# Four more down-weight tiles rounded early, the up result taken unscaled from PSUM, and 16-bit integers in the rounding

## The chip, the cores and the metric

The kernel runs as one program on the 8 NeuronCores of a Trainium2 chip. Each core takes half of one of the four sequences (1024 tokens) and reads all weights; the cores exchange nothing. The metric is the device time of the slowest core, as the median over runs of the same kernel.

## What is computed

The input x has shape (4, 2048, 2048). It is normalised, and the layer returns x + attention(xn) + ffn(xn). The change is in the feed-forward part:

```
def _quant_weight(w):
    scale = clip(mean(abs(w)), 1e-5, None)
    return clip(round(w / scale), -1, 1) * scale
def _quant_act(x):
    scale = 127 / clip(max(abs(x), axis=-1), 1e-5, None)
    return clip(round(x * scale), -128, 127) / scale
def bitlinear(x, w):
    return einsum('btc,oc->bto', _quant_act(x), _quant_weight(w))
h = bitlinear(x, w_gate_up)          # 2048 -> 2 x 8192
a, b = split(h, 2, axis=-1)
h = silu(a) * b
return bitlinear(h, w_down)          # 8192 -> 2048
```

So both weight matrices become -1, 0 or 1 times one scale for the whole matrix, which is the mean absolute value of all of it, and activations become integers with one scale for each token.

## The kernel before

Features lie along the 128 partitions and the core's 1024 tokens (`TL`) along the free axis. The attention stages come first; they end in a spill of the attention output (`att_spill`). While they run, the gate and up weights are read once to get their mean (`ppv`). Two stages are of interest here.

**Gate and up.** The loop runs over `NF` = 64 blocks f of 128 hidden features. Weights arrive in tiles of 128x2048 float32 (1 MB), two for a block: tile 2f (gate) and 2f+1 (up). The SP queue loads them into four buffers (`wgu_f`), each as soon as the first rounding operation on that buffer has run. VectorE's `ternary` multiplies by the inverse scale and writes an integer (L1375, `wgu_i`), which rounds, and then clips to -1..1 and writes bf16 (L1380, `wgut`, four buffers), two blocks ahead of use. TensorE (L1340) makes 32 matmuls of 512 columns into `pg`, then 32 into `pu`, two PSUM tiles each. VectorE multiplies the gate result by the token scale `r1rep` (L1412), ScalarE applies silu (L1354), VectorE multiplies the up result by `r1rep` (L1421, `ust`) and then by the silu result (L1431, `hst`). ScalarE takes the absolute value (L1356) and VectorE keeps the maximum `mxh` (L1398). Queue POOL spills h to memory (L1306), except for the last `NRES` = 4 blocks, which stay in `hres`. Each engine runs its instructions in the order written, and waits on semaphores.

In the same loop the down weights are read once to get their mean: up to block 47, POOL loads four tiles in three blocks (L1303) and ScalarE sums their absolute values (L1361). The scale is known after block `FS` = 50. In blocks 51 to 62 VectorE then rounds one down tile in each block into `wd_e`, in fp8 (`early`, L1389 and L1392): `NE` = 12 tiles. POOL loads them two blocks ahead (L1296).

**Down.** First the maximum becomes the token scale: eight transposes (L1515), two reductions, small operations on `sx2col`, a broadcast through TensorE (L1519) and a copy to `sx2rep`. Then comes the first down group. The 64 h tiles are taken in the order `f_order` (the four in `hres` first), numbered n. POOL loads them back through four buffers `hq` (L1490), VectorE multiplies by `sx2rep` and writes int16 (L1601, `hqi`, two buffers), ScalarE casts to bf16 into its place in `k2` (L1560), and TensorE makes eight matmuls (L1531), so that four output tiles grow side by side in all eight PSUM banks. Weight tile n//4 is used by four successive n; tiles 0 to 11 come from `wd_e`, and tiles 12 to 15 are rounded in this group, in front of n = 45, 49, 53 and 57 (L1568, L1573). The last twelve tiles of `k2` lie in the space of the weight tiles in `wd_e` that are no longer used.

After the group VectorE computes `r2rep` (L1603, L1605), rounds two more weight tiles and evicts four output tiles (`evict`: L1613, L1619, L1623), each with a residual and an attention tile that POOL loads. Then the other twelve output tiles follow (L1546), with four weight tiles each, loaded by SP (L1240) and rounded three buffers ahead.

Of the kernel before, what the change touches and what calls it, by code (L numbers as in the profile page):

```python
# [8 lines left out]
F32 = mybir.dt.float32  # L9
BF16 = mybir.dt.bfloat16  # L10
F8 = mybir.dt.float8e4
I32 = mybir.dt.int32
# [6 lines left out]
TL = 1024  # L19
# [134 lines left out]
def _program(nc, es, dram, out, k1_spill, att_spill, h_spill):  # L154
# [1070 lines left out]
    NE = 12  # L1225
# [4 lines left out]
    wd_e = _sb(es, nc, "wd_e", [128, NE * 2048], F8)  # L1230
    s_wdf = [sem(f"s_wdf{i}") for i in range(3)]
# [22 lines left out]
    wgu_i = _sb(ph8, nc, "wgu_i", [128, 2048], I32)  # L1254
    wgu_t = [_sb(ph8, nc, f"wgut{i}", [128, 2048], BF16) for i in range(NWT)]
    r1rep = _sb(ph8, nc, "r1rep", [128, TL])
# [3 lines left out]
    u_st = _sb(ph8, nc, "ust", [128, TL])  # L1260
# [7 lines left out]
    def h_tile(f):  # L1268
# [6 lines left out]
    s_ga_, s_silu, s_ub, s_h, s_hm = (sem("s_gsc"), sem("s_silu"), sem("s_usc"),  # L1275
                                      sem("s_h"), sem("s_hm"))
    with nc.Block() as block:
# [11 lines left out]
        def _(g):  # L1289
# [9 lines left out]
            for f in range(F0):  # L1299
# [8 lines left out]
                if FS - 1 <= f:  # L1308
                    early_load(f - FS + 1)
            for n in range(F0 - FS + 1, NE):  # L1310
                early_load(n)
# [4 lines left out]
        def _(t):  # L1316
# [6 lines left out]
            for f in range(NF):  # L1323
                if f == FS + 1:
                    t.wait_ge(s_ub, f - 1)
# [3 lines left out]
                for up in range(2):  # L1329
# [4 lines left out]
                    if f >= 2:  # L1334
                        t.wait_ge((s_ga_, s_ub)[up], f - 1)
                    elif k == 3:
                        t.wait_ge(s_rc, 1)
# [27 lines left out]
        def _(v):  # L1365
# [42 lines left out]
            for f in range(NF):  # L1408
# [7 lines left out]
                if f:  # L1416
                    maximum(f - 1)
                v.wait_ge(s_mm, 2 * f + 2)
                if f:
                    v.wait_ge(s_h, f)  # L1420
                v.tensor_tensor(u_st[:], pu[f % 2][:], r1rep[:],  # L1421
                                op=ALU.mult).then_inc(s_ub, 1)
                if f + 2 < NF:
                    ternary(2 * f + 5)
                if FS < f <= FS + NE:
                    early(f - FS - 1)
                v.wait_ge(s_silu, f + 1)
                v.wait_ge(s_ub, f + 1)
                if NHS <= f < F0:
                    v.wait_ge(s_sh[f % NHS], 16 * (f // NHS))  # L1430
                v.tensor_tensor(h_tile(f), u_st[:], s_st_[f % 2][:],  # L1431
                                op=ALU.mult).then_inc(s_h, 1)
# [14 lines left out]
    NK2 = NF - 2 * NRES - NE  # L1447
# [3 lines left out]
    for n, f in enumerate(f_order):  # L1451
        i, j = n - NK2, n - (NF - NE)
# [9 lines left out]
    r2rep = _sb(ph9, nc, "r2rep", [128, TL])  # L1462
    wd_f.append(_sb(ph9, nc, "wdf2", [128, 2048]))
    wd_i = _sb(ph9, nc, "wd_i", [128, 2048], I32)
    wd_t = [_sb(ph9, nc, f"wdt{i}", [128, 2048], BF16) for i in range(NDT)]

    diag2 = [r2rep[:, 128 * j:128 * (j + 1)] for j in range(QT)]
# [9 lines left out]
    with nc.Block() as block:  # L1477
# [75 lines left out]
        def _(a):  # L1553
            a.wait_ge(s_rp2, 1)
            a.copy(sx2rep[:], pd[1][:]).then_inc(s_rc2, 1)  # L1555
            for n, f in enumerate(f_order):
                a.wait_ge(s_hr, n + 1)
                if n >= NF - NE:
                    a.wait_ge(s_dm, n - (NF - NE) + 1)
# [94 lines left out]
```

## Time and profile before

| | us |
|---|---|
| median of 3 runs | 2387.46 (2385.91 to 2387.81) |
| profiled execution | 2392.03 |
| its span, slowest core | 2390.5 (cores 2366.7 to 2390.5) |
| TensorE matmuls busy | 1986.4 (83%) |
| VectorE busy | 1581.7 (66%) |
| ScalarE busy | 726.2 (30%) |
| GpSimd busy | 219.4 (9%) |
| granted TensorE clock, mean of this core | 0.923 |

The span is the time from the first to the last instruction on the slowest core. PE is TensorE, PEld its weight load, DVE is VectorE, ACT is ScalarE, POOL is GpSimd, and SP issues DMAs only. L with a number is a line of the kernel. In the rows below, `out<-in` names the tile written and the tiles read, and `<-` behind an idle time names what ended it. In this execution the gate and up stage takes TensorE from 993.2 to 1878 us, and the down stage from there to the end.

### The profile page before, as it was taken

To read this page: it belongs to the slowest core of one execution; us is meant where nothing else is said; L and a number is where in the kernel's file an instruction comes from. 1 tells how busy PE (TensorE), PEld (TensorE's weight loads), DVE (VectorE), ACT (ScalarE), POOL (GpSimd) and SP (SyncE) were. 2 spreads that over 40 slices of the span, in tenths; PEclk is the share of its full clock that TensorE was granted. 3 is DMA by queue.
4 is the path that set the end of the run, shared out by engine and by line. 5 is a ranking of instruction groups with operands and counts; after the bars stand their busy time and mean duration, and the time that the engine had idled before them with its cause. 6 is when DMAs were issued, how large, how long until landed. Compare 5 with 4: busy or idle time off the path is not lost. (4 is left out here: it accounts for less than half of the span.)

```text
span 2390.5 us, 31703 instructions; the slowest of 8 cores (2366.7 to 2390.5 us)
## 1 busy us (share of the span) xinstructions
PE 1986.4 (83%) x11720; PEld 1102.2 (46%) x11804; DVE 1581.7 (66%) x1607; ACT 726.2 (30%) x851; POOL 219.4 (9%) x340
## 2 busy tenths in 40 slices
PE   1355263797787999699999999999999796899997
PEld 1243242686676854344444444444444342344443
DVE  6787587575766736766676676676788567644552
ACT  3442243454454521133332332333111353000000
POOL 0000000000000000010110111110111021111110
PEclk9687675898999999899999999999999899999999
DMA  8889963899989879988888888888676387754551
GB/s 220 266 278 270 220 144 112 213 214 213 217 200 233 203 222 333 333 276 305 284 299 288 296 290 290 292 278 295 240 263 219 130 281 280 271 186 185 193 216 53
DMA packets 94041, 573.98 MB, mean 240 GB/s; under 512 B 11202, under 2 KB 11458, under 8 KB 37186
## 3 DMA queue, kind: packets, MB, share of 16 engines
q1 hardware_dynamic: 46546, 327.61, 39.6%
q0 software_dynamic: 46192, 240.15, 36.5%
q10 hardware_dynamic: 1152, 4.19, 0.4%
q8 instruction: 96, 1.57, 0.3%
q14 instruction: 55, 0.45, 0.1%
HBM read 579.25 MB, written 48.23 MB: 262 GB/s over the span
## 5 line engine op out<-in xcount | busy, mean ns | idle before, releaser
L1340 PE MATMUL pg<-k1r,wgut 128*128 128x512 bf16 x2048 | 452.9, 379 | 0.0
L1340 PE MATMUL pu<-k1r,wgut 128*128 128x512 bf16 x2048 | 452.5, 379 | 0.0
L200 DVE TENSOR_REDUCE ppcol<-ppv 128x1 f32<-128x2048 f32 x128 | 290.4, 2280 | 92.4 <-DMA ppv<-wgu 92.4
L887 PE MATMUL pw<-wob,wg_b 128*128 128x256 bf16 x2048 | 264.4, 286 | 59.7 <-DMA wg_b<-wgt 41.3
L1340 PEld LDWEIGHTS pg<-k1r,wgut 128*128 128x128 bf16 x2048 | 200.5, 98 | 241.5 <-issue 0.6
L1340 PEld LDWEIGHTS pu<-k1r,wgut 128*128 128x128 bf16 x2048 | 200.4, 98 | 241.6
L887 PEld LDWEIGHTS pw<-wob,wg_b 128*128 128x128 bf16 x2048 | 203.6, 102 | 93.7 <-issue 63.7
L1546 PE MATMUL pd<-k,wdt 128*128 128x512 bf16 x1036 | 232.4, 383 | 16.9 <-DVE hq L1619 11.0
L1356 ACT ACTIVATE gst<-hst 128x1024 f32<-128x1024 f32 x60 | 63.4, 1057 | 562.9 <-DVE hst L1431 562.9
L1380 DVE TENSOR_SCALAR wgut<-wgu_i 128x2048 bf16<-128x2048 int32 x128 | 157.1, 1228 | 22.5 <-DVE wgu_i L1375 22.0
L1546 PEld LDWEIGHTS pd<-k,wdt 128*128 128x128 bf16 x1056 | 104.0, 99 | 143.4 <-issue 21.1
L304 PE MATMUL tp<-identb,xntm 128*128 128x128 bf16 x256 | 30.2, 307 | 161.8 <-ACT xnT L375 91.1
L1375 DVE TENSOR_SCALAR wgu_i<-wguf,swcol 128x2048 int32<-128x2048 f32 x128 | 163.5, 1277 | 0.3
L1421 DVE TENSOR_TENSOR ust<-pu,r1rep 128x1024 f32<-128x1024 f32 x64 | 78.4, 1225 | 121.8 <-PE pu L1340 121.8
L1412 DVE TENSOR_TENSOR gst<-pg,r1rep 128x1024 f32<-128x1024 f32 x64 | 78.3, 1224 | 100.3 <-PE pg L1340 100.3
L1573 DVE TENSOR_SCALAR wdt<-wd_i 128x2048 bf16<-128x2048 int32 x52 | 63.8, 1228 | 93.9 <-PE pd L1546 89.9
L1361 ACT ACTIVATE wd_dump<-wdf 128x2048 bf16<-128x2048 f32 x64 | 121.5, 1898 | 2.6 <-DMA wdf<-wd 1.2
L1182 PE MATMUL pa<-qT,wcb 128*128 128x512 bf16 x501 | 109.9, 379 | 1.5 <-PEq L818 1.0
L989 ACT CAST wcb<-pw 128x256 bf16<-128x256 f32 x128 | 46.8, 365 | 190.9 <-PE pw L887 190.9
L304 PEld LDWEIGHTS tp<-identb,xntm 128*128 128x128 bf16 x256 | 25.1, 140 | 168.5 <-issue 167.2
L1601 DVE TENSOR_TENSOR hqi<-hq,sx2rep 128x1024 int16<-128x1024 f32 x60 | 73.0, 1224 | 36.5 <-DMA hq<-h_spill 33.4
L1306 POOL DMA_DIRECT2D h_spill<-hst x60 | 33.0, 550 | 683.1 <-DVE hst L1431 667.2
(224 smaller groups left out, 2343.5 us busy)
## 6 DMA issues: line engine op xcount, KB each, us to landing
ppv<-wgu SPq DMA_DIRECT2D x128, 1024.0 KB, 9.4
wguf<-wgu SPq DMA_DIRECT2D x128, 1024.0 KB, 7.4
wdf<-wd POOLq DMA_DIRECT2D x76, 1024.0 KB, 8.8
wdf<-wd SPq DMA_DIRECT2D x52, 1024.0 KB, 8.1
wob<-wo POOLq DMA_DIRECT2D x32, 1024.0 KB, 12.2
h_spill<-hst POOLq DMA_DIRECT2D x60, 512.0 KB, 4.2
hq<-h_spill POOLq DMA_DIRECT2D x60, 512.0 KB, 5.8
xt<-x_tm POOLq DMA_DIRECT2D x16, 1024.0 KB, 8.4
```

What stands on the lines that cost most here:

```text
L200: v.reduce_sum(ppcol[:, n:n + 1], pp_v[n % NPV][:], axis=AX.X, apply_absolute_value=True).then_inc(s_ppv, 1)
L887: mm = t.matmul(pw[k % 2][:, 0:256], wg_b[ft][:, 128 * i:128 * (i + 1)], wo_b[un % 2][:, 256 * i:256 * (i + 1)], start=i == 0, stop=i == 15)
L1182: mm = t.matmul(pa[cc % 2][:, 512 * th:512 * (th + 1)], wcb[f][:, 128 * cc:128 * (cc + 1)], qT3[:, f, 512 * th:512 * (th + 1)], start=f == ...
L1340: mm = t.matmul(heads(bank[:, 512 * th:512 * (th + 1)], 4), wgu_t[k % NWT][:, 128 * c:128 * (c + 1)], k1r4[:, 4 * th:4 * (th + 1), c, :], ...
L1361: a.activation(wd_dump[:], wd_s[k % NDS][:], AF.Abs, accum_out=ppcol[:, NSUM + k:NSUM + k + 1]).then_inc(s_wda, 1)
L1375: v.tensor_scalar(wgu_i[:], wgu_f[k % NWF][:], swcol[:, 1:2], None, ALU.mult).then_inc(s_wr, 1)
L1380: v.tensor_scalar(wgu_t[k % NWT][:], wgu_i[:], -1.0, 1.0, ALU.max, ALU.min).then_inc(s_wq, 1)
L1412: v.tensor_tensor(g_st[f % 2][:], pg[f % 2][:], r1rep[:], op=ALU.mult).then_inc(s_ga_, 1)
L1421: v.tensor_tensor(u_st[:], pu[f % 2][:], r1rep[:], op=ALU.mult).then_inc(s_ub, 1)
L1546: mm = t.matmul(pd[cc % 4][:, 512 * th:512 * (th + 1)], wd_t[k % NDT][:, 128 * fl:128 * (fl + 1)], k2[f][:, 512 * th:512 * (th + 1)], star ...
L1573: v.tensor_scalar(wd_t[k % NDT][:], wd_i[:], -1.0, 1.0, ALU.max, ALU.min).then_inc(s_dq, 1)
L1601: v.tensor_tensor(hq_i[n % 2][:], h_in, sx2rep[:], op=ALU.mult).then_inc(s_hr, 1)
```

## The change

- `NE` goes from 12 to 16, so all weight tiles of the first down group are rounded in the gate and up stage. They are spread over the same blocks 51 to 62, four in three blocks (`early_tiles`), and POOL's loads follow the same rule, two blocks ahead.
- VectorE takes the up result from PSUM and multiplies it by the silu result alone. h is thus kept without the factor `r1rep`; that factor goes into the maximum (`mxh_g` times `r1col`), into `sx2col` and into `r2rep`. The multiplication now waits for silu, for the spill three blocks ago and for the absolute value of that block.
- The integers between the two rounding operations (`wgu_i`, `wd_i`) are 16-bit instead of 32-bit.
- `r1rep` lives to the end, and r2rep is computed in its place. `k2` keeps fifteen tiles in `wd_e` (`NOV`) instead of twelve, so the last one, n = 63, waits for weight tile 14 to be finished.

```diff
-    NE = 12
+    NE = 16
...
-    wgu_i = _sb(ph8, nc, "wgu_i", [128, 2048], I32)
+    wgu_i = _sb(ph8, nc, "wgu_i", [128, 2048], mybir.dt.int16)
...
+    def early_tiles(f):
+        return range(max(0, min(NE, 4 * (f - FS - 1) // 3)),
+                     max(0, min(NE, 4 * (f - FS) // 3)))
...
-                if FS - 1 <= f:
-                    early_load(f - FS + 1)
-            for n in range(F0 - FS + 1, NE):
-                early_load(n)
+                for n in early_tiles(f + 2):
+                    early_load(n)
+            for f in range(F0, NF):
+                for n in early_tiles(f + 2):
+                    early_load(n)
...
-                        t.wait_ge((s_ga_, s_ub)[up], f - 1)
+                        t.wait_ge((s_ga_, s_h)[up], f - 1)
...
+                v.wait_ge(s_silu, f + 1)
                 v.wait_ge(s_mm, 2 * f + 2)
-                if f:
-                    v.wait_ge(s_h, f)
-                v.tensor_tensor(u_st[:], pu[f % 2][:], r1rep[:],
-                                op=ALU.mult).then_inc(s_ub, 1)
+                if NHS <= f < F0:
+                    v.wait_ge(s_sh[f % NHS], 16 * (f // NHS))
+                    v.wait_ge(s_abs, f - NHS + 1)
+                v.tensor_tensor(h_tile(f), pu[f % 2][:], s_st_[f % 2][:],
+                                op=ALU.mult).then_inc(s_h, 1)
                 if f + 2 < NF:
                     ternary(2 * f + 5)
-                if FS < f <= FS + NE:
-                    early(f - FS - 1)
-                v.wait_ge(s_silu, f + 1)
-                v.wait_ge(s_ub, f + 1)
-                if NHS <= f < F0:
-                    v.wait_ge(s_sh[f % NHS], 16 * (f // NHS))
-                v.tensor_tensor(h_tile(f), u_st[:], s_st_[f % 2][:],
-                                op=ALU.mult).then_inc(s_h, 1)
+                for n in early_tiles(f):
+                    early(n)
...
-    NK2 = NF - 2 * NRES - NE
+    NOV = NE - 1
+    NK2 = NF - 2 * NRES - NOV
...
-    r2rep = _sb(ph9, nc, "r2rep", [128, TL])
+    r2rep = r1rep
...
-    wd_i = _sb(ph9, nc, "wd_i", [128, 2048], I32)
+    wd_i = _sb(ph9, nc, "wd_i", [128, 2048], mybir.dt.int16)
...
-                if n >= NF - NE:
-                    a.wait_ge(s_dm, n - (NF - NE) + 1)
+                if n >= NF - NOV:
+                    a.wait_ge(s_dm, n - (NF - NOV) + 1)
...
+            mv.inc(v.tensor_tensor(mxh_g[:], mxh_g[:], r1col[:], op=ALU.mult))
+            v.wait_ge(s_mv, mv.n)
...
-            mv.inc(v.tensor_scalar(sx2col[:], sx2col[:], 127.0, None, ALU.mult))
+            mv.inc(v.scalar_tensor_tensor(sx2col[:], sx2col[:], 127.0, r1col[:],
+                                          ALU.mult, ALU.mult))
...
-            v.reciprocal(r2rep[:], sx2rep[:]).then_inc(s_r2, 1)
+            v.wait_ge(s_hr, NF)
+            v.reciprocal(sx2rep[:], sx2rep[:]).then_inc(s_r2, 1)
             v.wait_ge(s_r2, 1)
-            v.tensor_scalar(r2rep[:], r2rep[:], swcol[:, 2:3], None,
-                            ALU.mult).then_inc(s_r2, 1)
+            v.scalar_tensor_tensor(r2rep[:], sx2rep[:], swcol[:, 2:3], r1rep[:],
+                                   ALU.mult, ALU.mult).then_inc(s_r2, 1)
```

## Rows read from the trace of the kernel before

**Rows 1.** The page: the chain of waits that ended last, span share by line.
```profile
PE pd L1546 13%; DMA hq<-h_spill 3%; DVE hqi L1601 1%; DMA hqi<-att_spill 0%; DVE r2rep L1603 0%; DVE wd_i L1568 0%; DVE hq L1619 0%; PE pd L1519 0%; DVE hq L1623 0%; DVE wdt L1573 0%; DVE hq L1613 0%; ACT k L1560 0%; PE pd L1515 0%; DVE r2rep L1590 0%; ACT L1555 0%
```

**Rows 2.** Stretches: us, then busy us (and instructions) of PE, PEld, DVE, ACT, POOL; clock, DMA, GB/s.
```profile
1100.00:1600.00 500.00, 500.00 (x2319) 226.68 (x2317) 346.54 (x291) 167.01 (x169) 53.13 (x84) 1.00 0.83 292
1688.00:1876.00 188.00, 188.00 (x874) 85.43 (x873) 153.80 (x136) 29.64 (x28) 21.62 (x23) 1.00 0.64 227
1976.00:2024.10 48.10, 35.75 (x158) 15.08 (x160) 36.23 (x28) 20.34 (x20) 11.24 (x20) 1.00 0.80 283
2080.00:2375.00 295.00, 293.58 (x1341) 133.61 (x1366) 136.47 (x111) 0.00 (x0) 31.56 (x28) 1.00 0.48 181
```

**Rows 3.** Timeline of PE around the first output tiles: start, us, what [idle before].
```profile
2035.14 15.66 PE L1546 MATMUL pd<-k,wdt 128*128 128x512 bf16 x63 [11.03 <-DVE hq L1619]
2055.59 4.65 PE L1546 MATMUL pd<-k,wdt 128*128 128x512 bf16 x13 [4.79 <-DVE wdt L1573]
```

**Rows 4.** Timeline of PE and DVE in the first down group.
```profile
1898.25 77.86 PE L1531 MATMUL pd<-k,wd_e 128*128 128x512 bf16 x344 [5.37 <-ACT k L1560]
...
1915.51 3.77 DVE L1601 TENSOR_TENSOR hqi<-hq,sx2rep 128x1024 int16<-128x1024 f32 x3 [2.43 <-DMA hq<-h_spill]
...
1974.12 1.23 DVE L1601 TENSOR_TENSOR hqi<-hq,sx2rep 128x1024 int16<-128x1024 f32 x1 [1.41 <-DMA hq<-h_spill]
...
2018.35 1.23 DVE L1601 TENSOR_TENSOR hqi<-hq,sx2rep 128x1024 int16<-128x1024 f32 x1 [0.57 <-DMA hq<-h_spill]
```

**Rows 5.** Groups by shape: count, busy us, mean ns, idle before.
```profile
L1568 DVE TENSOR_SCALAR wd_i<-wdf,swcol 128x2048 int32<-128x2048 f32 x52 | 66.8, 1284 | 4.4 <-DVE wdt L1573 0.5 <-DVE r2rep L1605 0.2
L1573 DVE TENSOR_SCALAR wdt<-wd_i 128x2048 bf16<-128x2048 int32 x52 | 63.8, 1228 | 93.9 <-PE pd L1546 89.9 <-DVE wd_i L1568 3.7
L1605 DVE TENSOR_SCALAR r2rep<-r2rep,swcol 128x1024 f32<-128x1024 f32 x1 | 0.8, 753 | 0.1
...
L492 DVE TENSOR_SCALAR k1i<-xnf,sx_g 128x2048 int16<-128x2048 f32 x8 | 10.3, 1287 | 1.3 <-DVE sx_g L488 1.2
L1075 DVE TENSOR_TENSOR p_sw<-p_sw,tri_s 128x1024 bf16<-128x1024 bf16 x32 | 21.9, 684 | 26.3 <-ACT p_sw L976 26.3
L200 DVE TENSOR_REDUCE ppcol<-ppv 128x1 f32<-128x2048 f32 x128 | 290.4, 2280 | 92.4 <-DMA ppv<-wgu 92.4
```

**Rows 6.** DMA issues at 1910 to 1970, then at 1975 to 2018 us.
```profile
hq<-h_spill POOLq DMA_DIRECT2D x33, 512.0 KB, 5.5
...
hq<-h_spill POOLq DMA_DIRECT2D x16, 512.0 KB, 7.1
wdf<-wd SPq DMA_DIRECT2D x4, 1024.0 KB, 8.2
```

**Rows 7.** Pieces of the chain in the first down group and after it: start, us.
```profile
1975.88 8.72 DMA hq<-h_spill
2014.52 3.66 DMA hq<-h_spill
2041.58 7.42 DMA hqi<-att_spill
```

**Rows 8.** Timeline of the gate and up stage's end.
```profile
1826.93 1.29 DVE L1389 TENSOR_SCALAR wgu_i<-wdf,swcol 128x2048 int32<-128x2048 f32 x1 [0.18 <-DVE wgut L1380]
1830.60 1.22 DVE L1412 TENSOR_TENSOR gst<-pg,r1rep 128x1024 f32<-128x1024 f32 x1
1836.75 1.23 DVE L1421 TENSOR_TENSOR ust<-pu,r1rep 128x1024 f32<-128x1024 f32 x1 [1.20 <-PE pu L1340]
1844.42 1.22 DVE L1412 TENSOR_TENSOR gst<-pg,r1rep 128x1024 f32<-128x1024 f32 x1
...
1878.19 1.23 DVE L1421 TENSOR_TENSOR ust<-pu,r1rep 128x1024 f32<-128x1024 f32 x1 [4.55 <-PE pu L1340]
1879.52 1.23 DVE L1431 TENSOR_TENSOR hres<-ust,sst 128x1024 f32<-128x1024 f32 x1
1886.45 0.17 DVE L1583 TENSOR_SCALAR sx2col<-mxh_g 128x8 f32<-128x8 f32 x1
```

More of the change, by code:

```diff
@@ L1230, in _program @@
     wd_e = _sb(es, nc, "wd_e", [128, NE * 2048], F8)
+    r1rep = _sb(es, nc, "r1rep", [128, TL])
     s_wdf = [sem(f"s_wdf{i}") for i in range(3)]
@@ L1253, in _program @@
     wd_dump = _sb(ph8, nc, "wd_dump", [128, 2048], BF16)
-    wgu_i = _sb(ph8, nc, "wgu_i", [128, 2048], I32)
+    wgu_i = _sb(ph8, nc, "wgu_i", [128, 2048], mybir.dt.int16)
     wgu_t = [_sb(ph8, nc, f"wgut{i}", [128, 2048], BF16) for i in range(NWT)]
-    r1rep = _sb(ph8, nc, "r1rep", [128, TL])
     diag = [_sb(ph8, nc, f"diag{j}", [128, 128]) for j in range(QT)]
@@ L1259, in _program @@
     s_st_ = [_sb(ph8, nc, f"sst{i}", [128, TL]) for i in range(2)]
-    u_st = _sb(ph8, nc, "ust", [128, TL])
     h_st = [_sb(ph8, nc, f"hst{i}", [128, TL]) for i in range(NHS)]
@@ L1274, in _program @@
     s_abs = sem("s_abs")
-    s_ga_, s_silu, s_ub, s_h, s_hm = (sem("s_gsc"), sem("s_silu"), sem("s_usc"),
-                                      sem("s_h"), sem("s_hm"))
+    s_ga_, s_silu, s_h, s_hm = sem("s_gsc"), sem("s_silu"), sem("s_h"), sem("s_hm")
+    def early_tiles(f):
+        return range(max(0, min(NE, 4 * (f - FS - 1) // 3)),
+                     max(0, min(NE, 4 * (f - FS) // 3)))
     with nc.Block() as block:
@@ L1324, in _ @@
                 if f == FS + 1:
-                    t.wait_ge(s_ub, f - 1)
+                    t.wait_ge(s_h, f - 1)
                     t.wait_ge(s_mv, 4)
@@ L1451, in _program @@
     for n, f in enumerate(f_order):
-        i, j = n - NK2, n - (NF - NE)
+        i, j = n - NK2, n - (NF - NOV)
         if j >= 0:
@@ L1461, in _program @@
     sx2rep = _sb(ph9, nc, "sx2rep", [128, TL])
-    r2rep = _sb(ph9, nc, "r2rep", [128, TL])
+    r2rep = r1rep
     wd_f.append(_sb(ph9, nc, "wdf2", [128, 2048]))
-    wd_i = _sb(ph9, nc, "wd_i", [128, 2048], I32)
+    wd_i = _sb(ph9, nc, "wd_i", [128, 2048], mybir.dt.int16)
     wd_t = [_sb(ph9, nc, f"wdt{i}", [128, 2048], BF16) for i in range(NDT)]
-    diag2 = [r2rep[:, 128 * j:128 * (j + 1)] for j in range(QT)]
+    diag2 = [wd_t[NDT - 1][:].bitcast(F32)[:, 128 * j:128 * (j + 1)] for j in range(QT)]
     xres, ores, atres = hq[0:2], hq[2:4], hq_i
```

## The prediction

> **What bounds the kernel now.** I read the chain of waits first [rows 1]: of what ended last, TensorE's down matmuls (L1546) hold 13% of the span and the loads `hq<-h_spill` 3%, some 70 us of waiting for data ahead of them. Then the stretches by engine [rows 2]. In the gate and up stage TensorE is busy without a gap (500.00 of 500 us, granted clock 1.00, which is the 2.4 GHz level), while VectorE is busy 69% and, in the last 188 us where the early roundings sit, 82%. So what VectorE saves in that stage is worth nothing except before TensorE starts and after it ends. In the last 295 us TensorE has hardly a gap either (293.58 busy). What is left is between: in 1976.0 to 2024.1 it is busy 35.75 of 48.10 us; then it stands 11.03 us until the first output tile is evicted, and 4.79 us until a weight tile is rounded [rows 3]. These three places and the tail of the gate and up stage are where the edits can be felt.
>
> What sets the pace of the first down group: h comes back from memory through four buffers, VectorE quantizes a tile (`hqi`), ScalarE casts it, TensorE uses it. Counting `hqi` in the trace (n = 0 to 63), n=12 starts at 1915.51, n=44 at 1974.12 and n=63 at 2018.35 [rows 4]. That is 58.61 / 32 = 1.83 us a tile up to n=44 and 44.23 / 19 = 2.33 us after it. TensorE needs less: a step of the gate and up stage is 64 matmuls of the same shape in 13.82 us (1830.60 to 1844.42) [rows 8], 0.216 each, so the eight of one h tile are 1.73 us. Exactly at n=45 the first of the four roundings of weight tiles 12 to 15 stands in VectorE's order.
>
> **The change, part by part.** The sum is made on the profiled execution: span 2390.5 us, time 2392.0, 1.5 outside the span; the median of the runs is 2387.46, 4.6 below, and I subtract the same gain from it.
>
> (a) *Four roundings out of the first down group.* Each is 1.28 + 1.23 us of VectorE [rows 5], and each frees a buffer that SP refills with 1 MB. That traffic is felt: `hq` loads land in a median of 5.5 us in 1910 to 1970 and 7.1 us in 1975 to 2018, where four 1 MB loads (8.2 us each) run beside them [rows 6]; the chain has one of 8.72 us [rows 7]. With four buffers a turn is landing, 0.5 us of issue and 1.24 us of `hqi`: (5.5+0.5+1.24)/4 = 1.81, which is the measured 1.83. After the change neither the roundings nor their refills are there, so I run the last 19 tiles at 1.83: 34.8 us instead of 44.2, **9.4 us** less. The ends: nothing, if the loads stay as slow as they are (below); and 18 us if every load landed in the 3.66 us of the last one [rows 7], since (3.66+0.5+1.24)/4 = 1.35 a tile. I take the rate of the stretch just before, the same work. TensorE does not limit this: begun at 1898.25 [rows 4], 64 tiles of 1.73 end at 2009.0, and n=63's `hqi` would start at 2008.9, with 1.2 + 1.1 us to its operand. The new wait of the last casts (k2 of n=63 lies where weight tile 14 was, so group 14, n=56 to 59, must be finished) asks for TensorE past n=59, which is 1898.25 + 60 x 1.73 = 2002.1, or about 2005 if it trails its operands; the cast is due at 2010.2. Covered by some 5 us. Behind that cast only the reciprocal and POOL's residual loads are queued; if the cover went, they would slip by as much as it falls short.
>
> (b) *The same roundings in the gate and up stage.* A step is 13.82 us, and VectorE is idle 1.20 us of it with one early tile in it [rows 8], so 12.6 us of work. The change takes the up scaling out (1.15 start to start) and shortens the second rounding of two tiles; a step with two early tiles (4 of the 12) adds 1.29 + 1.23 and two waits of 0.18 for VectorE's own result [rows 8], 2.9. That is 12.6 - 1.15 - 1.08 + 2.9 = 13.3 us, under 13.82 even there, and 10.4 in the other eight. Cost zero, hidden behind TensorE; if the second rounding did not shorten at all it would be 14.4 in the double steps and 11.5 in the single ones, and weights rounded a step ahead absorb 0.6. Memory: three steps need 6 + 4 + 1.5 = 11.5 MB, and the earlier steps already do exactly that (four down tiles for the sum of absolute values in three steps) at 292 GB/s with TensorE full [rows 2]. POOL waits inside a pair of loads for VectorE's previous early rounding, which holds back the spill of the next h by part of a step; there are three h buffers, so two steps of slack. The same SP loads for tiles 16 and 17 still follow the last two early roundings.
>
> (c) *Up result without the token scale.* In place of two operations (`ust`, which reads PSUM, and `hres`, which reads SBUF, 1.23 us each) [rows 8] there is one that reads PSUM and the silu tile, again 1.23. Inside the stage this is covered as in (b). The new wait for silu delays no one: silu has its input half a step earlier, and what queues behind is a rounding due a step later. At the end it counts: h of the last step starts 1.33 us after `ust` [rows 8], and the absolute value, the maximum and the transposes follow it. **-1.3 us**. Added in the head of the down stage: one 128x8 product, 0.17 [rows 8] + 0.1 of wait, **+0.3**. Bounds: it cannot save more than 1.33, and if the new read were twice as long it would still be +1.2 - 1.3, about nothing.
>
> (d) *16-bit integers.* float32 to int16 costs what it costs to int32 (1287 ns for the same shape at L492 against 1284 at L1568) [rows 5]. int16 to bf16 isn't in the trace. From above: 1.23, as int32. From below: bf16 tensor by tensor takes 0.68 (L1075) where float32 takes 1.23, so two narrow values go where one did; the same halving gives about 0.69. Still higher, 2.28, is the one-element rate (L200). I take 0.69, as every operand is then 16 bits wide; -0.54 per weight tile. The early tiles are written as fp8, for which I leave 1.23. The Trainium skill ("VectorE: DVE Perf Modes", What auto-detection actually checks) agrees in kind: four elements a cycle need every tensor 16-bit and both ends in SBUF; its table has 693 ns for 2048, and by it the fp8 form stays at two a cycle. No row of before shows either.
> It is felt in two places. Between `hqi` n=63 and the first L1546 matmul VectorE does the reciprocal, the product for r2rep, two roundings, an add and an eviction, 2018.35 to 2035.14: -1.08, then +0.47 since the product with r1rep is a two-tensor operation (1.23 against the 0.75 of L1605) and +0.1 for the wait before it: **-0.5**. The residual load issued 3 us after n=63 lands in 6 to 8, in time. Then the 4.79 us gap ends with one rounding: **-0.5**. The 7.42 us load in front of it [rows 7] stays.
>
> Sum: -9.4 - 1.3 + 0.3 - 0.5 - 0.5 = **-11.4**: span 2379.1, profiled time 2380.6; on the median 2387.46 - 11.4 = **2376.0 us**. What is late next: the same `hq` loads at 1.83 against 1.74, and the eviction gap of 11 us, which the change keeps.
>
> **Rivals.** *A: the loads are slow by themselves.* The last third of h comes in 7 to 9 us whatever runs beside it; then VectorE's idle time swallows the roundings and (a) is nothing: 2387.46 - 2.0 = 2385.5, no change. For it: VectorE stands idle before `hqi` there too. Against: the slow landings begin with the first refill, and n=45 follows the rounding directly. *B, slower: the int16 source drops the second rounding to one element a cycle*, 2.28 us (L200's rate). Over three steps (single, single, double) VectorE has 24.9 + 10d us for 41.5, d being the second rounding (7.8 in a step without it, and 1.6 more for the second early tile), so it decides from d = 1.65. At 2.28 it is 47.7: 6.3 us over, four times, 25 us, less about 10 of lookahead, so TensorE loses 15; the two places of (d) lose 1.6 each more than forecast; 2376.0 + 15 + 4.7 = 2395.7. For it: no row with an int16 source on VectorE. Against: every float32 and int32 form of this operation runs at two a cycle, and the narrow ones are never slower. *C: the ring gets faster than before n=44*, because a turn without roundings also stays even: 1.6 a tile gives 13.8 for (a) and 2371.6. *D: double steps do make TensorE wait*, 1 us in each of four, or the int16 form brings nothing: 2377.6 to 2381.
>
> **How the numbers follow.** Forecast 0.76 (own range 2373 to 2379), A 0.07, B 0.04, C 0.06, D 0.07. Range 2370 to 2384: below it half of C's lower end is given up, above it A and B. No change means within 0.2%, 4.8 us, about what these runs can tell apart; faster is below 2382.7: forecast, C and D, 0.89; same 0.07; slower 0.04.
>
> **What would show it.** `hqi` n=44 to 63 in 35 us, landings of `hq` near 5.5 to the end, TensorE idle between the first L1531 matmul and its last under 5 us instead of 12; `wgut` near 0.69 and `wd_e` near 1.23; TensorE without a gap in the gate and up stage; first `hres` of the down stage about 1.0 us sooner after TensorE's last up matmul. Wrong if `hqi` keeps 2.3 us a tile with no roundings between, or if L1340 shows idle time in its last 190 us.

## The result, and the profile after

The changed kernel was first measured at 0.9964 of the kernel before (95% interval 0.9947 to 0.9980), which is 8.6 us less than 2387.3; its median is 2378.43 us. All ratios and medians behind the prediction are of undisturbed executions alone, since in five of the nine executions of this batch one die ran at a lower clock. Two later measurements of the same kernel gave 0.9934 (0.9922 to 0.9947) and 0.9932 (0.9911 to 0.9952), with medians of 2373.25 and 2371.12 us. Faster, by 9 to 16 us; 11.4 were forecast.

The page of the changed kernel, the chain of waits by line, answers [rows 1]; the lines are now numbered as in the changed kernel, where L1604 writes `hqi` and L1607 is the reciprocal:

```profile
PE pd L1546 13%; DMA hq<-h_spill 3%; DVE hqi L1604 1%; DMA hqi<-att_spill 0%; DVE sx2rep L1607 0%; DVE hq L1623 0%; ACT k L1560 0%; DVE wd_i L1568 0%; PE pd L1519 0%; DVE hq L1627 0%; DVE hq L1617 0%; PE pd L1515 0%; DVE wdt L1593 0%; DVE wdt L1573 0%; DVE r1rep L1609 0%
```

The same two lines lead it. What moved is seen in the stretches (columns as in [rows 2]; this core is some microseconds earlier in the program, and the third row is the last part of its first down group):

```profile
1083.00:1583.00 500.00, 500.00 (x2319) 226.67 (x2317) 265.66 (x253) 168.65 (x168) 60.86 (x84) 1.00 0.94 292
1678.00:1866.00 188.00, 188.00 (x874) 85.38 (x873) 135.67 (x130) 28.61 (x27) 23.02 (x27) 1.00 0.76 247
1961.00:2008.00 47.00, 44.88 (x208) 19.96 (x205) 33.42 (x24) 24.54 (x24) 12.53 (x24) 1.00 0.74 248
```

TensorE is still busy all of the gate and up stage, with VectorE at 53% where it was 69%, and at 72% in the part with the early tiles where it was 82%. In the last part of the first down group TensorE is busy 44.88 of 47.00 us, where [rows 2] had 35.75 of 48.10. The 2.12 us that are missing lie behind the group's last matmul, which ends at 2005.88: inside the group this core's TensorE has no idle time at all. As a mean of the eight cores it is idle 0.6 us in the group, where it was 10.8. The gaps of [rows 3] are still there, in the timeline of PE:

```profile
1892.26 73.75 PE L1531 MATMUL pd<-k,wd_e 128*128 128x512 bf16 x328 [4.99 <-ACT k L1560]
...
2017.08 15.81 PE L1546 MATMUL pd<-k,wdt 128*128 128x512 bf16 x64 [11.19 <-DVE hq L1623]
2037.77 4.00 PE L1546 MATMUL pd<-k,wdt 128*128 128x512 bf16 x10 [4.89 <-DVE wdt L1573]
```

The groups by shape show what became of the operations of [rows 5] and [rows 8]:

```profile
L1383 DVE TENSOR_SCALAR wgut<-wgu_i 128x2048 bf16<-128x2048 int16 x127 | 88.2, 694 | 22.7 <-DVE wgu_i L1378 22.4
L1568 DVE TENSOR_SCALAR wd_i<-wdf,swcol 128x2048 int16<-128x2048 f32 x48 | 61.7, 1285 | 6.9 <-DMA wdf<-wd 3.0 <-DVE r1rep L1609 0.2
L1395 DVE TENSOR_SCALAR wd_e<-wgu_i 128x2048 fp8e4<-128x2048 int16 x16 | 19.6, 1227 | 1.7
L1426 DVE TENSOR_TENSOR hst<-pu,sst 128x1024 f32<-128x1024 f32 x60 | 73.5, 1225 | 150.3 <-PE pu L1343 150.3
L1609 DVE SCALAR_TENSOR_TENSOR r1rep<-sx2rep,swcol,r1rep 128x1024 f32<-128x1024 f32 x1 | 1.3, 1285 | 0.1
```

A clip from int16 to bf16 takes 694 ns where it took 1228 from int32 [rows 5], the one that writes fp8 1227 as before, and the product that reads PSUM 1225.

To compare whole kernels I cut every core's trace at the same instructions. These are means over the eight cores, in us, worked out from first and last starts; "head" runs from TensorE's last matmul start in the gate and up stage to the first `hqi`, "gap" from the last `hqi` to the first matmul of the fifth output tile, "rest" from there to the last matmul.

| kernel | gate and up | head | first to last `hqi` | gap | rest | sum |
|---|---|---|---|---|---|---|
| before | 884.5 | 17.7 | 122.5 | 16.9 | 339.7 | 1381.2 |
| changed | 884.7 | 16.6 | 111.7 | 16.3 | 338.9 | 1368.1 |
| changed, second time | 884.5 | 16.6 | 111.7 | 16.3 | 338.4 | 1367.4 |
| changed, third time | 884.5 | 16.6 | 110.5 | 16.3 | 338.3 | 1366.1 |
| 12 early tiles | 884.7 | 16.6 | 122.2 | 16.6 | 338.5 | 1378.6 |
| refills only | 884.3 | 16.4 | 123.1 | 16.3 | 338.5 | 1378.5 |
| roundings only | 884.4 | 16.5 | 112.8 | 16.4 | 337.8 | 1367.9 |
| early tiles alone | 884.5 | 17.6 | 112.1 | 15.7 | 338.8 | 1368.7 |
| overload | 884.6 | 24.9 | 112.1 | 16.3 | 338.5 | 1376.3 |
| refills held, kernel before | 884.4 | 17.6 | 117.4 | 17.6 | 341.7 | 1378.6 |
| six buffers | 884.5 | 16.5 | 96.5 | 24.9 | 338.6 | 1361.0 |
| six buffers and the rest | 884.6 | 16.6 | 96.7 | 20.8 | 331.3 | 1349.9 |

So of 13.1 us between the first two rows 10.8 lie in the first down group, 1.1 in the head, 0.6 in the gap and 0.8 in the rest. Ahead of the first gate matmul the instructions are the same, but a core gets there anywhere between 964 and 994 us in these traces, and the metric takes the slowest of eight: that is more than the spread of any stage behind it. A figure that depends less on the slowest core is the mean of the eight cores' spans, taken over the same executions as the ratios: it is 15.6 and 14.1 us below that of the kernel before in the two later measurements.

The last matmul start is followed by 15.7 to 16.0 us of work on every core of every kernel of the table but the last, which has 16.8. The table's sum leaves this out.

### The profile page after: what moved, and what is told of

It reads as the page before. It is cut to its first block and busy times, and to the rows that moved or that the text cites. A ratio compares the mean times of both kernels' runs of the same rounds, so it can differ in the third digit from the quotient of the medians.

```text
span 2372.7 us, 31655 instructions; the slowest of 8 cores (2352.9 to 2372.7 us)
## 1 busy us (share of the span) xinstructions
PE 1988.7 (84%) x11804; PEld 1102.2 (46%) x11804; DVE 1417.8 (60%) x1544; ACT 728.9 (31%) x851; POOL 226.5 (10%) x344
## 5 line engine op out<-in xcount | busy, mean ns | idle before, releaser
L1546 PE MATMUL pd<-k,wdt 128*128 128x512 bf16 x984 | 218.2, 383 | 16.1 <-DVE hq L1623 11.2
L1415 DVE TENSOR_TENSOR gst<-pg,r1rep 128x1024 f32<-128x1024 f32 x64 | 78.4, 1224 | 188.4 <-PE pg L1343 188.4
L1378 DVE TENSOR_SCALAR wgu_i<-wguf,swcol 128x2048 int16<-128x2048 f32 x128 | 163.4, 1277 | 0.3
L1426 DVE TENSOR_TENSOR hst<-pu,sst 128x1024 f32<-128x1024 f32 x60 | 73.5, 1225 | 150.3 <-PE pu L1343 150.3
L1546 PEld LDWEIGHTS pd<-k,wdt 128*128 128x128 bf16 x984 | 96.9, 99 | 135.3 <-issue 21.6
L1357 ACT ACTIVATE sst<-gst 128x1024 f32<-128x1024 f32 x64 | 67.8, 1060 | 232.8 <-DVE gst L1415 232.6
L1308 POOL DMA_DIRECT2D h_spill<-hst x60 | 46.7, 778 | 594.2 <-DVE hst L1426 578.5
L1383 DVE TENSOR_SCALAR wgut<-wgu_i 128x2048 bf16<-128x2048 int16 x128 | 88.9, 694 | 22.8 <-DVE wgu_i L1378 22.4
L1573 DVE TENSOR_SCALAR wdt<-wd_i 128x2048 bf16<-128x2048 int16 x48 | 33.3, 694 | 108.3 <-PE pd L1546 105.6
```

The costliest lines, as they stand in the source:

```text
L1357: a.activation(s_st_[f % 2][:], g_st[f % 2][:], AF.Silu).then_inc(s_silu, 1)
L1378: v.tensor_scalar(wgu_i[:], wgu_f[k % NWF][:], swcol[:, 1:2], None, ALU.mult).then_inc(s_wr, 1)
L1383: v.tensor_scalar(wgu_t[k % NWT][:], wgu_i[:], -1.0, 1.0, ALU.max, ALU.min).then_inc(s_wq, 1)
L1415: v.tensor_tensor(g_st[f % 2][:], pg[f % 2][:], r1rep[:], op=ALU.mult).then_inc(s_ga_, 1)
L1426: v.tensor_tensor(h_tile(f), pu[f % 2][:], s_st_[f % 2][:], op=ALU.mult).then_inc(s_h, 1)
L1546: mm = t.matmul(pd[cc % 4][:, 512 * th:512 * (th + 1)], wd_t[k % NDT][:, 128 * fl:128 * (fl + 1)], k2[f][:, 512 * th:512 * (th + 1)], star ...
```

## The experiments

**The changed kernel again.**

> The changed kernel again, unaltered. Theory (the forecast's sum, as the first profile bears it out): 9 to 13 us less than the kernel before on every core, made up of about 1.0 in the head of the down stage, 9 to 12 in the first down group (first to last hqi 111 us instead of 123) and 0.5 before the first output tile. Rival: the first profile fell on a lucky execution, and the first down group takes 115 us or more in this one. The ratio to the kernel before should lie at 0.995 to 0.9965.

Measured: 0.9934, 2373.25 us. First to last `hqi` 111.7, head 16.6, all as in the first trace. The ratio lies below the expected 0.995 to 0.9965, so this expectation missed on the time and held on the stages.

**12 early tiles instead of 16**, the other two edits kept.

```diff
-    NE = 16
+    NE = 12
```

> The changed kernel with 12 early tiles instead of 16: four roundings and their refills are back in the first down group, the unscaled up result and the 16-bit integers stay. If the four tiles carry the gain, as forecast, first to last hqi is again 119 to 122 us (each rounding 2.0 us instead of 2.5), the time is 8 to 10 us above the changed kernel, and only about 2 us below the kernel before. Rival A of the forecast (the loads are slow by themselves in the last third): first to last hqi within 2 us of the changed kernel, hq landings alike, time alike.

Measured: 0.9985 (0.9971 to 0.9999), 2386.52 us. The group is at 122.2, as long as in the kernel before, although each rounding in it is 0.54 us shorter. The `hq` loads of its last part land late again (DMA issues at 1965 to 2010 us, columns as in [rows 6]), and VectorE stands still behind them:

```profile
hq<-h_spill POOLq DMA_DIRECT2D x20, 512.0 KB, 7.0
wdf<-wd SPq DMA_DIRECT2D x4, 1024.0 KB, 7.9
...
1992.61 1.22 DVE L1604 TENSOR_TENSOR hqi<-hq,sx2rep 128x1024 int16<-128x1024 f32 x1 [2.60 <-DMA hq<-h_spill]
1993.75 1.28 DVE L1568 TENSOR_SCALAR wd_i<-wdf,swcol 128x2048 int16<-128x2048 f32 x1
2002.83 1.22 DVE L1604 TENSOR_TENSOR hqi<-hq,sx2rep 128x1024 int16<-128x1024 f32 x1 [3.35 <-DMA hq<-h_spill]
```

The other two edits bring the remaining 3.6 us (0.0015 of 2387; the interval allows 0.2 to 6.9, and the stages show 2.6). The stages put this kernel 10.5 us above the changed one; by the ratios it is 5 to 13, where 8 to 10 were expected. That four roundings of 2.0 us cost as much as four of 2.5 spoke against VectorE's time as the cause; the next two runs take it apart.

**Refills only.** Four extra loads of 1 MB in the group, no roundings.

```diff
+                if m == NDF:
+                    s.wait_ge(s_wdf[2], 16)
+                    for i in range(4):
+                        s.wait_ge(s_hr, 45 + 4 * i)
+                        if i:
+                            s.wait_ge(s_dum, 16 * i)
+                        s.dma_start(out=wd_f[2][:], in_=dram["wd"][128 * wd_order[NE + 2]:128 * (wd_order[NE + 2] + 1), :]
+                                    ).then_inc(s_dum, 16)
```

> The changed kernel with four extra loads of 1 MB in the first down group (the same weight tile again and again into the third weight buffer, started when n = 45, 49, 53 and 57 minus one are quantized) and no roundings there. It tells the two halves of what was taken out of the group. Theory now, from the run with 12 early tiles, where roundings 0.5 us shorter each left first to last hqi as long as before: the refills' traffic slows the h loads and that is nearly all, so first to last hqi is 119 to 122 us and the time 7 to 10 us above the changed kernel. Rival, the forecast's other reading (VectorE's time in the ring): 113 us or less, and the time within 2 us.

Measured: 0.9981 (0.9966 to 0.9997), 2384.46 us. The group is at 123.1: all of the kernel before's loss with no rounding in it. The h loads issued at 1965 to 2010 us, then the timeline of PE with the waits that the traffic makes:

```profile
hq<-h_spill POOLq DMA_DIRECT2D x19, 512.0 KB, 7.5
...
1982.17 4.90 PE L1540 MATMUL pd<-hres,wd_e 128*128 128x512 bf16 x16 [3.93 <-ACT hres L1569]
1995.70 8.42 PE L1540 MATMUL pd<-wd_e 128*128 128x512 bf16 x32 [3.44 <-ACT wd_e L1569]
2005.13 7.07 PE L1540 MATMUL pd<-wd_e 128*128 128x512 bf16 x32 [1.02 <-ACT wd_e L1569]
```

**Roundings only.** The same four places, each with a rounding of weight tile 0 whose result isn't used, and no load.

```diff
+                if n in (45, 49, 53, 57):
+                    i = (n - 45) // 4
...
+                    v.tensor_scalar(wd_i[:], wd_f[0][:], swcol[:, 3:4], None,
+                                    ALU.mult).then_inc(s_dum, 1)
...
+                    v.tensor_scalar(wd_t[0][:], wd_i[:], -1.0, 1.0, ALU.max,
+                                    ALU.min).then_inc(s_dum, 1)
```

> The changed kernel with four extra roundings in front of n = 45, 49, 53 and 57 (2.0 us of VectorE each, result unused), and no load with them. If the traffic is nearly all, VectorE's waiting for h loads (26 us in the group) swallows most of the 8 us: first to last hqi 112 to 114 us. If VectorE's time in the ring of four buffers counts, each 2.0 us is added in full: 118 to 120 us, and the time 7 to 8 us above the changed kernel.

Measured: 0.9943 (0.9924 to 0.9961), 2375.89 us. The group is at 112.8, 1.1 us more for 8 us of added work; on seven of the eight cores it is 110.3 to 113.9, on one 117.1. The loads land as quickly as in the changed kernel, with as much of VectorE's time taken as with 12 early tiles (DMA issues at 1965 to 2010 us):

```profile
hq<-h_spill POOLq DMA_DIRECT2D x18, 512.0 KB, 5.3
```

Taken one at a time, then, the refills bring back all of the 10.8 us and the roundings little; how the two share it when both are there is taken up behind the run with the refills held. Even with the roundings in it, VectorE waits 24.6 us for h loads in this group. As a mean of the eight cores its idle time before `hqi` is 33.2 us here and 40.0 in the changed kernel: the roundings fill 6.8 us of waiting with 8 us of work. Its waits for h loads in 1890 to 2050 us (total, times, longest):

```profile
DVE hqi L1613 <- DMA hq<-h_spill: 24.6, 27, 2.2
```

**Early tiles alone.** 16 early tiles, but 32-bit integers and the scaled up result in the gate and up stage.

```diff
-    wgu_i = _sb(ph8, nc, "wgu_i", [128, 2048], mybir.dt.int16)
+    wgu_i = _sb(ph8, nc, "wgu_i", [128, 2048], I32)
+    u_st = _sb(ph8, nc, "ust", [128, TL])
...
+                v.tensor_tensor(u_st[:], pu[f % 2][:], r1rep[:],
+                                op=ALU.mult).then_inc(s_ub, 1)
```

> The 16 early tiles kept, the other two edits undone where VectorE is busiest: in the gate and up stage 32-bit integers and the up result scaled from PSUM as before (the down stage keeps 16-bit integers). VectorE then has 12.6 us of work in a step with one early tile and 15.5 in one with two, 40.7 in three steps of 41.4. If only the mean counts, TensorE has no gap in the stage and the time is 1 us above the changed kernel (the tail's 1.3 back, 0.3 of the head saved). If a double step alone decides (15.5 against 13.8), TensorE waits some 1.5 us in each of four, 6 us in all, and the time is 7 us above the changed kernel: then the other two edits were what made room for the first.

Measured: 0.9958 (0.9943 to 0.9974), 2377.18 us. Stretch of the end of the gate and up stage:

```profile
1660.00:1855.00 195.00, 195.00 (x906) 88.58 (x905) 168.34 (x148) 31.18 (x31) 24.18 (x28) 1.00 0.73 247
```

TensorE has no gap with VectorE at 86%: three steps together count, not the double one. The head is back at 17.6, the group stays at 112.1, and the stages sum to 0.6 us above the changed kernel. The times lie 0.0024 apart, 5.7 us, with intervals that overlap by 0.0004; no stage from the first gate matmul on shows that difference, so I read it as the draw ahead of them, which is argued and not shown. (The mean of the eight cores' spans is 2366.0 us here, and 2364.5, 2361.1 and 2362.3 in the three measurements of the changed kernel.)

**Overload.** The second rounding operation of each early tile made three times.

```diff
+                for i in range(2):
+                    v.tensor_scalar(wd_e[:, 2048 * n:2048 * (n + 1)], wgu_i[:], -1.0, 1.0,
+                                    ALU.max, ALU.min, saturate=False).then_inc(s_ex2, 1)
+                    v.wait_ge(s_ex2, 2 * n + i + 1)
```

> The changed kernel with the second rounding operation of each early tile made three times instead of once: 2 x 1.4 us more of VectorE for a tile, 45 us over the 16 tiles, in blocks 51 to 62. Work per three steps becomes about 10.4 + 10.4 + 13.3 + 4 x 2.8 = 45.3 us against 41.4. If the forecast's account of rival B is right (three-step mean decides, about 10 us of lookahead), TensorE waits 4 x 3.9 - 10 = 6 us in the stage, between 2 and 12. Rival: VectorE is so loosely coupled that nothing shows (0 us); or each overfull step costs its whole excess, some 20 us.

Measured: 0.9973 (0.9963 to 0.9984), 2382.05 us, 9 us above the changed kernel, so about the price expected, but not at the place: gate and up is 884.6, without a wait of TensorE, and all is in the head, 24.9 instead of 16.6. VectorE's backlog does not reach the weights, it is handed on to the last block. The timeline there, first in the changed kernel, then with the early tiles alone (where VectorE is a little late), then with the overload. The PE row is the last up result, L1415, L1417 and L1419 scale the last gate result, and the row behind is the first operation on the last up result:

```profile
1866.47 7.07 PE L1343 MATMUL pu<-k1r,wgut 128*128 128x512 bf16 x32
1866.81 1.22 DVE L1415 TENSOR_TENSOR gst<-pg,r1rep 128x1024 f32<-128x1024 f32 x1 [0.49 <-PE pg L1343]
1873.65 1.23 DVE L1426 TENSOR_TENSOR hres<-pu,sst 128x1024 f32<-128x1024 f32 x1 [4.48 <-PE pu L1343]
```

```profile
1864.08 7.07 PE L1345 MATMUL pu<-k1r,wgut 128*128 128x512 bf16 x32
1865.04 1.22 DVE L1417 TENSOR_TENSOR gst<-pg,r1rep 128x1024 f32<-128x1024 f32 x1
1871.33 1.23 DVE L1426 TENSOR_TENSOR ust<-pu,r1rep 128x1024 f32<-128x1024 f32 x1 [3.66 <-PE pu L1345]
```

```profile
1863.98 7.07 PE L1343 MATMUL pu<-k1r,wgut 128*128 128x512 bf16 x32
1873.16 2.56 DVE L1396 TENSOR_SCALAR wd_e<-wgu_i 128x2048 fp8e4<-128x2048 int16 x2
1876.97 1.22 DVE L1419 TENSOR_TENSOR gst<-pg,r1rep 128x1024 f32<-128x1024 f32 x1
1879.56 1.22 DVE L1430 TENSOR_TENSOR hres<-pu,sst 128x1024 f32<-128x1024 f32 x1 [0.24 <-ACT sst L1357]
```

In the changed kernel the scaling of the last gate result waits 0.49 us for TensorE, and the product that follows it waits another 4.48. With the overload that product starts 2.59 us after the scaling and waits only for silu. So in the changed kernel the scaling could start as late as 1873.65 - 2.59 = 1871.06, which is 4.25 us later than it does, before the product is late: the margin behind the double step of block 62 is 0.49 + 4.25 = 4.7 us of VectorE's work. The other rows bear this out. Counted from the start of the last up matmuls, the scaling starts at 0.34 us in the changed kernel, at 0.96 with the early tiles alone (the idle time before it is gone, and the head is as in the kernel before), and at 12.99 with the overload. That is 12.65 later, less the 4.25 it is 8.4, and the head grew by 8.3. On all eight cores these rows agree within 0.04 us.

**Refills held, in the kernel before.**

```diff
+                if m == NDF + 1:
+                    s.wait_ge(s_hr, NF)
```

> The kernel before, with nothing changed but SP's weight loads: the refills after the first one wait until all h tiles are quantized (three of the four 1 MB loads leave the first down group; the four roundings stay in it). If the refills' traffic is what costs the group its 11 us, first to last hqi falls by three quarters of it, from 122.5 to 114 to 116 us, and the time by 5 to 8 us, unless the held loads are late for the two roundings after the group, which would give back up to 4. Rival: the roundings' own time counts on the kernel before, where each is 2.5 us: then 120 us or more.

Measured: 0.9996 (0.9970 to 1.0021), 2384.61 us. The group falls to 117.4, 5.1 us less and not the 6.5 to 8.5 expected, and the held loads then meet the residual loads of the first evictions: gap 17.6 instead of 16.9, rest 341.7 instead of 339.7. In sum 2.6 us in the stages, and no difference that the times can tell. Holding the traffic back moves it to where it hurts again; the change removes it to a stage that has room.

The group itself falls by less than three quarters of the 10.8 us, though three of the four refills are gone and the loads are nearly as quick as without any (DMA issues at 1965 to 2010 us):

```profile
hq<-h_spill POOLq DMA_DIRECT2D x19, 512.0 KB, 5.7
wdf<-wd SPq DMA_DIRECT2D x1, 1024.0 KB, 9.0
```

So the roundings are not free here. The forecast's formula for the ring tells how much the landings explain. The table has means over the eight cores, in us: the last 19 tiles (`hqi` n = 44 to 63), the mean landing of the h loads issued behind n = 43, and 19 x (landing + 0.5 + 1.24) / 4.

| kernel | refills, roundings in it | n = 44 to 63 | landing | by the formula | above it |
|---|---|---|---|---|---|
| before | 4, 4 of 2.5 us | 45.2 | 7.02 | 41.6 | 3.6 |
| 12 early tiles | 4, 4 of 2.0 us | 45.1 | 7.21 | 42.5 | 2.6 |
| refills only | 4, none | 45.7 | 7.98 | 46.2 | -0.5 |
| refills held, kernel before | 1, 4 of 2.5 us | 40.1 | 5.78 | 35.7 | 4.4 |
| roundings only | none, 4 of 2.0 us | 36.0 | 5.35 | 33.7 | 2.3 |
| changed | none | 34.2 | 5.35 | 33.7 | 0.5 |

Of the 11.0 us between the first and the last row some 8 go with the slower landings and some 3 with the roundings. This split is an estimate by the formula. What the runs show without it is that the two don't add up: without roundings the same four refills slow the h loads more (7.98 us) and the loss is the same, without refills the roundings cost 1 to 2 us, and with one refill beside them half of the loss stays.

**The changed kernel a third time.**

> The changed kernel once more, as the two measurements of it so far lie apart (0.9964 and 0.9934 of the kernel before). The stages from the first gate matmul on took 13 us less in both traces (mean of the cores), which is 0.9945. Theory: the difference is the draw of the attention stages ahead of it, which the change does not touch, so this lies between the two, 0.994 to 0.996. Rival: the true gain is the lower one, 8 to 9 us, and the stages show 115 us or more for the first down group in this trace.

Measured: 0.9932, 2371.12 us, group 110.5. The ratio is below the expected band, like the second one. The gain is 13 us in the stages (15.1 in this trace) and rather 15 than 9 in the times.

**Six buffers for the h loads.**

```diff
-    NHQ, NDF, NDT = 4, 3, 3
+    NHQ, NDF, NDT = 6, 3, 3
...
+    hq += [wd_f[2][:, 0:TL], wd_f[2][:, TL:2 * TL]]
...
+                if m == 2:
+                    s.wait_ge(s_hr, NF)
```

> The changed kernel with six buffers for the h loads instead of four (the third weight buffer serves as two of them until all h tiles are quantized, and is filled with its weight tile after that). The forecast holds that a turn of the ring (landing, issue, hqi) divided by the buffers sets the pace: (5.5+0.5+1.24)/6 = 1.2 us a tile, so VectorE runs ahead of TensorE's 1.73; TensorE's own idle time in the group goes from 3 to under 1 us, last hqi comes some 10 us before TensorE is done, and the reciprocal and the two roundings are hidden: the gap before the first output tile falls from 11 to 3 to 5 us, and the time is 8 to 10 us below the changed kernel. Rival: memory is the limit at 286 GB/s for this core, the pace stays 1.7 to 1.8, landings grow to 8 us or more, and nothing is gained.

Measured: 0.9907 (0.9871 to 0.9943), 2368.87 us; in the stages 7.1 us below the changed kernel, while the times, from three executions, can't tell the two apart (the intervals overlap). The last `hqi` comes 15.2 us sooner, and the gap before the fifth output tile, TensorE's idle time in it, is 7.15 us instead of 11.19 on the profiled core (5.6 instead of 11.2 as a mean of the eight); a load lands in 7.5 us, not 5.4 (DMA issues at 1900 to 1990 us, stretches, timeline of PE):

```profile
hq<-h_spill POOLq DMA_DIRECT2D x35, 512.0 KB, 7.5
...
1894.40:1910.00 15.60, 15.60 (x61) 6.57 (x62) 14.15 (x12) 12.45 (x12) 4.75 (x9) 0.83 0.66 190
1910.00:1960.00 50.00, 50.00 (x234) 22.68 (x232) 37.85 (x32) 32.41 (x31) 16.36 (x31) 1.00 1.00 327
...
2014.73 16.08 PE L1549 MATMUL pd<-k,wdt 128*128 128x512 bf16 x64 [7.15 <-DVE hq L1626]
```

A memory limit at 286 GB/s is excluded: 327 GB/s flow in 1910 to 1960. But six buffers at 7.5 us of landing are (7.5+0.5+1.24)/6 = 1.54 us a tile, not 1.2. What ends the gap now is the loads for the first eviction, for which VectorE waits 10.1 us (its waits in 1890 to 2060 us, then a timeline):

```profile
DVE hq L1620 <- DMA hqi<-att_spill: 16.4, 2, 10.1
...
1989.60 6.55 DVE L1610 RECIPROCAL sx2rep<-sx2rep 128x1024 f32<-128x1024 f32 x1
2000.77 1.04 ACT L1563 CAST wd_e<-hqi 128x1024 bf16<-128x1024 int16 x1 [5.86 <-PE pd L1534]
2002.37 0.53 POOL L1500 DMA_DIRECT2D hq<-x_fm  x1 [19.57 <-ACT wd_e L1563]
```

These loads start late because of the change itself. POOL issues them behind the last cast, and the last cast (n = 63) goes into the place of weight tile 14, so it has to wait until TensorE is past n = 59. In the changed kernel that wait costs nothing; here the last cast starts 11.3 us after its `hqi`, on the eight cores 10.7 to 11.4. This is the wait that the forecast called covered by some 5 us, and what is left of the gap hangs on it in this chain; how much it costs by itself no run tells.

**Six buffers and the rest.** Besides the six buffers: the reciprocal in four pieces inside the group, two weight tiles rounded in it, an eviction that reads PSUM before it waits for the residual.

```diff
+                if n in (20, 26, 32, 38):
+                    i = (n - 20) // 6
+                    c = slice(256 * i, 256 * (i + 1))
+                    v.reciprocal(rsc[:, c], sx2rep[:, c]).then_inc(s_r2, 1)
+                    v.wait_ge(s_r2, 2 * i + 1)
+                    v.scalar_tensor_tensor(r2rep[:, c], rsc[:, c], swcol[:, 2:3], r1rep[:, c],
+                                           ALU.mult, ALU.mult).then_inc(s_r2, 1)
+                if n in (44, 50):
+                    ternary((n - 44) // 6)
...
                 v.tensor_tensor(o[:], pd[cc % 4][:], r2rep[:],
                                 op=ALU.mult).then_inc(s_do, 1)
+                v.wait_ge(s_xr[cc % 2], 16 * (cc // 2 + 1))
+                v.wait_ge(s_ar[cc % 2], 16 * (cc // 2 + 1))
...
-            ternary(16 - NE)
-            ternary(17 - NE)
-            for cc in range(4):
-                evict(cc)
+            ternary(2)
+            evict(0)
+            evict(1)
+            ternary(3)
+            evict(2)
+            evict(3)
```

> The six buffers, and besides: the token factor r2rep is computed in four pieces inside the first down group, weight tiles 0 and 1 of the last stage are rounded at n = 44 and 50 (their refills wait for the last h tile), tile 2 right after the group and tile 3 between the second and third eviction, and an eviction reads PSUM before it waits for the residual. If six buffers give VectorE the lead that the theory says, the gap before the first output tile falls from 11 to under 3 us and the 4.9 us gap after it vanishes: 14 to 18 us below the changed kernel, 0.987 or so of the kernel before. Rival: the added VectorE work uses up the lead, or the load of weight tile 2 behind the last h tile is late; then no better than the six buffers alone.

Measured: 0.9875 (0.9848 to 0.9903), 2358.56 us, 18.2 us below the changed kernel in the stages, of which the longer work behind the last matmul gives back 1.0; the times have it some 14 us below the two later measurements of the changed kernel. Both gaps of [rows 3] are gone: TensorE starts 1.58 us after the group's last matmul, and all eight cores need 331.3 us from there, where they needed 336.8 to 341.2 (first trace of the changed kernel). The last cast is as late as with six buffers alone (10.7 to 11.4 us behind its `hqi`), but TensorE's restart no longer hangs on the residual loads, since the eviction reads PSUM first. It beats both kernels. Which of the added edits brings how much is not parted by any run.

```profile
2008.52 16.13 PE L1550 MATMUL pd<-k,wdt 128*128 128x512 bf16 x74 [1.58 <-DVE hq L1624]
```

## Why the prediction was right, and where not

- *What bounds the kernel.* Right. TensorE's gate and up stage takes 884.0 to 885.3 us on every core of every kernel here, whatever VectorE does; all gains and losses lie behind it.
- *(a), 9.4 us.* The place was right and the size somewhat small: as means of eight cores the 19 tiles behind n=44 went from 45.2 to 34.2 us, 11.0 less, and the tiles ahead of it stayed (77.3 and 77.5). The profiled cores alone have 8.9 (44.2 before, 35.3 after) and, by their draw, 3.0 more ahead of n=44. The cause was only half named: the step put roundings and refills into one term. The two runs that part them show 123.1 with refills alone and 112.8 with roundings alone. With the ring's formula it is mostly the landing time (5.4 us in the last part of the group instead of 7.1 [rows 6]) that changed; VectorE's own time is some 3 us of it, by the estimate above. The DMA rows of after, at 1905 to 1963 and at 1969 to 2002 us:

```profile
hq<-h_spill POOLq DMA_DIRECT2D x32, 512.0 KB, 5.3
...
hq<-h_spill POOLq DMA_DIRECT2D x15, 512.0 KB, 5.4
```

- *TensorE does not limit (a); the late cast is covered.* Right: in the three traces of the changed kernel the last cast starts 0.14 us after its `hqi` on every core. With six buffers the cover goes, and the residual loads slip just as the step said they would. But the sum's last line, which names the same `hq` loads "at 1.83 against 1.74" as late next, left more to gain inside the group than there is: TensorE is idle 0.6 us in it. With six buffers no wait of TensorE for a tile shows, and the group still takes it 112.8 us, 2 more than 64 x 1.73 = 110.6, since its granted clock is 0.83 in the first 15.6 us (rows of the six-buffer kernel above). The changed kernel is at 113.8, 1.0 above that.
- *(b), nothing.* Right. At the end of the stage the step did not look: it compared the double step (13.3) with 13.82 and relied on lookahead, but the last double step, block 62, is followed by the tail, where there is nothing to look ahead to. There 4.7 us of VectorE's work are left as margin (the overload's rows).
- *(c), -1.3 + 0.3.* Right: the head is 1.1 shorter, and back when the scaled up result is back. The new product costs 0.17 and its wait 0.11.
- *(d).* Right in its operations: 694 ns, and 1227 for fp8. The Trainium skill ("VectorE: DVE Perf Modes", What auto-detection actually checks) gives its fastest mode only where every tensor is 16-bit and source and destination are in SBUF, and both rows agree with it. The gap is 0.6 shorter (-0.5 forecast; the last product took 1.28, not 1.23). The second place, -0.5 before the sixth weight tile, failed on the profiled core: TensorE's idle time there is 4.89 instead of 4.79, since the attention tile's load took 8.27 us where [rows 7] has 7.42. Over all cores the rest is 0.8 shorter, with a spread of 336.8 to 341.2, so this term is not resolved.
- *The sum.* 11.4 forecast, 13.1 in the stages, 8.6, 15.8 and 16.2 in the three ratios. In the stages (a) is 1.4 to 1.6 us more than its term, and the others are within 0.3. The rest of the spread between the three ratios lies ahead of the stages; that it is the draw there is argued from the starts of the first gate matmul, not shown by a run.
- *Rivals.* A is excluded: in the changed kernel the loads stay at 5.4 us to the end. B's condition never came, and its price was put at the wrong place: overload does not stop TensorE in the stage, it lengthens the tail, 8.3 us for 45 us of added work. By the expectation's own count that overload was 4 x 3.9 = 16 us over the stage's time, where B had 25; an overload of B's size was not run. (B's last term, 4.7, is three roundings at 1.6, two in the first place and one in the second, not two as its words say.) C did not come by itself (34.2 / 19 = 1.80 us a tile, not 1.6); six buffers bring it, 15.2 us in the group, of which 7 reach the end. D is excluded by the run with the early tiles alone.

## What to carry to other kernels

When an operation is moved out of a latency-bound loop, count the transfers that it sets off as well as its own time: here four loads of 1 MB alone cost 11 us and four roundings alone 1 us, and with both it is still 11, so taking out the roundings alone would have brought nothing. Look at where the moved work ends: a stage bound by TensorE hides VectorE's work only as far as the last step, and the margin to read is VectorE's idle time in the last step, added up to the operation that the tail hangs on (here 4.7 us; the first wait alone, 0.49, would mislead). And a ring of buffers is set by landing time over depth: reusing a tile that is idle in that loop as two more buffers took 15 us off the loop. How much of that reaches the end (7 us here) depends on what was hidden behind the old limit: TensorE's own 110.6 us, and a wait that the change had added, harmless until then.

## What was not expected of the hardware

Landing times answer to the traffic of the core's own other queue: `hq` loads of 0.5 MB land in 5.3 to 5.4 us with four buffers and no refill beside them, and in 7.0 to 7.5 us beside 1 MB refills, while the core as a whole moves more (at 1965 to 2010 us 325 GB/s with 12 early tiles and 307 with refills only, against 254 with roundings only). With six buffers they land in 7.5 us too, though no refill runs beside them (315 GB/s at 1900 to 1990 us). VectorE's scalar-tensor-tensor with float32 took 1285 ns for 128x1024, 60 more than a tensor-tensor product of that size. The two forms of rounding operation lie as far apart, 1285 ns with the factor read from `swcol` and 1227 with constants; whether the factor is the reason is not shown.
